# Weight products of two attentions: worked out where they are used, or ahead of everything and kept in DRAM

## The chip, the cores and the metric

The kernel runs on one core of a Trainium2 chip as one program. The metric is the device time in microseconds (us) of an execution, the median of several.

## The reference

Four layers act in turn on x (16 sequences of 128 rows, 256 wide); each has an attention over a context (16 x 128 rows, 128 wide) and a feed-forward part, each behind a layer norm and with x added back:

```python
x = x + L0_xattn(layernorm(x), ctx, pos)        # 32 heads of 8, axial rotation of q and k
x = x + L0_ffn(layernorm(x))                    # product-key experts, top 8 of 8 x 8
x = x + L1_xattn(layernorm(x), ctx, mask)       # 16 heads of 128, 8 of keys and values
x = x + L1_ffn(layernorm(x))                    # 7 experts, top 2, and a shared one
x = x + L2_xattn(layernorm(x), ctx)             # 16 heads of 16, normed q and k, two contexts
x = x + L2_ffn(layernorm(x))                    # ternary weights
x = x + L3_xattn(layernorm(x), ctx)             # 16 heads of 128, normed q and k
x = x + L3_ffn(layernorm(x))                    # block-quantized weights and activations
```

Two attentions matter here. In L1 the scores of head h are (x Wq_h)(ctx Wk_g)^T / sqrt(128), with g the group of h, and the output is the sum over heads of P_h (ctx Wv_g) Wo_h. Nothing stands between q and k but the two weights, and nothing between v and the output but two others; so Wq_h Wk_g^T (256 x 128 for each head) and Wv_g Wo_h (128 x 256) can take their places. In L3 q and k are normed, so that only Wv_h Wo_h can be merged.

## The kernel before, in words

The eight sublayers are parts 0 to 7: 0 is L0's attention, 1 its feed-forward, 2 and 3 those of L1 (with 8 and 9 for the expert tiles and the shared expert), 4 and 5 L2, 6 and 7 L3. A block is one sequence of 128 rows; each part does 16 blocks. The rows of x stay in SBUF all along. The weights of a part and its work tiles lie in one of two regions (`area[0]`, `area[1]` and `work[0]`, `work[1]`), taken in turn: `ROOM` (line 254) names for each part the one whose last block frees its memory, and loads for it wait for that.

What each engine does, and in which order, is written out by hand. `STEPS` (line 36) and `ONCE` (line 62) list the steps of each part with the number of pieces and the engines that take part; `ORDER` holds a string for each engine (T for TensorE, called PE in the profile, V for VectorE or DVE, A for ScalarE or ACT, G for GpSimd or POOL, S for the DMA queue of SyncE, SP), in which each letter is a step and its next occurrence the next block or piece; `timetable()` (line 258) turns the strings into lists. Each engine runs its list in that order, with semaphores between engines. A step on PE writes one or two of eight PSUM banks, set by `BANKS` (line 147 on); `room()` waits until the bank's last reader is through, `full` and `freed` name the semaphore counts for "written" and "read".

The steps that the change touches:

- `cA` of part 2 (PE line 1121, ACT line 1531): eight pieces of four 128x128 matmuls each, Wq_h Wk_g^T for two heads; ACT copies the bank over Wq, scaled. `cB` of part 2 (PE line 1128, ACT line 1535): eight pieces of two 128x256 matmuls, Wv_g Wo_h, copied over Wo. `cB` of part 6 (PE line 1290, ACT line 1646): the same for L3. All fp32. The weights come by `weights()` on SP (line 736) after part 0, or part 4, has ended.
- The start of part 0: x, constants, context and L0's weights come in on SP (lines 820 to 832), then eight `zero` writes of a DRAM buffer for the experts' rows (line 861) and the loads of part 1 (lines 742 on). On PE: `vp` (values, line 973), `xT` (transposes of the normed rows, lines 937 and 938), `qk` (projections, lines 958 to 961), `tqk` (transposes of the rotated q and k, line 985), `mx` and `st` (scores, the first for the row maximum, line 1011), `tq2` (second transposes, line 1019), `pv` (line 1038), `tb` (line 1048). In the trace an fp32 matmul counts as two.
- `q` and `wo` of part 2 wait for the last `cA` and `cB`, as `wo`, `tk` and `pt` of part 6 wait for its last `cB`.

Of the kernel before, what the change touches and what calls it, by code (L numbers as in the profile page):

```python
# [75 lines left out]
        "eeabaababaacadbdcdbadfdZagdbdgehhhghdcigdfhhhhdgbigdhjhhhgdkcigafdhhehhgdbigdahhhjhdkcgfadghihhdbhdgihgehhdgchjgdfkh"  # L76
        "hhhgdiibedghhacjgdhhkgfidhhhhegdbgdiahhghcgdhjhhhhfkdieigdbahgjdhkgdchghfdhhhheidgbagihhhdghjcgdkhhhhfdiiegdbghhjhdg"
        "kcgdhlhhhhfiiegdbjdgkhhgdhhcgdilhhhhedfmigdbjdgkhgdhhhcgifdhhhhlgdiehgdhjchgdhkgdfhhhhdgeiidghhcjgdhhkgdfhhhhdgeiidg"
        "hhcjdghhkdghfidhhhgdighhdjgnkhhfhhgogmhhooigienhjghhhkhghhophlmiionpjokpmpoolnqppmooppooowppnqplowpoomqpplnoowppmoop"
        "qwoppnooppwqplowompnlowpmoorpqnplopmonpoorlpooqmpnlooompxponpqppoolopxqprpomppnoooqlpopmoonolppmqppooolppxonqpopmoop"  # L80
        "pnxqppoxoppowrqppooosppxotosspqpttsssptpsttqtxsstusuxtuurvvvvsstutsrusvvtsytzuussttvvuttCusssutvvyuzvvrtussrututCsvv"
        "AuuAvvtBssytzuuBsvvsttvuurvssCuuttvrsvytvuttuzvsstsAsCuuvvyuvvBtsrttzsssAuutBvvuytzsuvvytCtuusszttyvuvvCussztuAvtruv"
        "vuAssCsyuzvvBttrtssAtutBsCusyvrtzuuBvvvsAsttystutCuzvvAuuBvvtBsssCtrtuutssCvyutzuvAvvtBussutytzuuCvvvrvAssAtytzuussB"
# [232 lines left out]
def program(nc, A, out):  # L316
    with ExitStack() as ctx:
# [385 lines left out]
        def loaded(s):  # L703
            return w_in[s], 16 * n_w[s]
# [2013 lines left out]
```

## Time and profile before

| | |
|---|---|
| time, median of 3 runs | 1970.88 us (1969.33 to 1971.13) |
| profiled execution | span 1967.4 us, 44931 instructions; its own time beside the span is not listed |
| PE busy | 1890.1 us (96%) |
| DVE busy | 1641.0 us (83%) |
| ACT busy | 1259.5 us (64%) |
| POOL busy | 769.4 us (39%) |
| HBM read, written | 115.85 MB, 96.99 MB |

The profile is of one execution. Its span runs from the first to the last recorded instruction; the time of a run is taken outside and holds a little more. Busy shares are averages over the whole program: what one stage is worth is read from the views by stretches, waits and time.

### The profile page before, as it was taken

The numbers are of one execution on the slowest core, as the hardware profiler recorded it, in microseconds if no ns is written. First come the engines' busy times: TensorE is split into PE (matmuls) and PEld (weight loads), VectorE is DVE, ScalarE is ACT, GpSimd is POOL, SyncE is SP. The second block draws the span as 40 slices with busy tenths as digits, with TensorE's granted clock in tenths as the row PEclk, the third lists the DMA queues.
The fourth block names the chain that finished last, engine by engine and source line by source line (L and its number), as shares of the span: only waits on it lengthen the run. The fifth ranks groups of instructions, "written<-read, shape, count | busy, mean of one in ns | idle before, by whom it ended". The sixth has DMA issues, their size and how long they took to land. (4 is left out here: it accounts for less than half of the span.)

```text
span 1967.4 us, 44931 instructions
## 1 busy us (share of the span) xinstructions
PE 1890.1 (96%) x15558; PEld 1505.5 (77%) x15558; DVE 1641.0 (83%) x4453; ACT 1259.5 (64%) x3210; POOL 769.4 (39%) x1122
## 2 busy tenths in 40 slices
PE   5999999999999999999799899999999999999998
PEld 3777899989988888888699777897565666566666
DVE  6888899998978998886755689886889998988897
ACT  3878888788865455554465566865676656656652
POOL 6443021000011223222102887513877666666540
PEclk8999999999999999999899999999999999999999
DMA  9500210000034433434222001016776455555540
GB/s 328 183 2 3 92 45 2 2 2 2 2 113 132 151 120 129 161 117 135 78 87 68 28 28 55 2 61 212 239 229 219 152 166 161 186 170 169 182 145 27
DMA packets 227290, 215.82 MB, mean 110 GB/s; under 512 B 25934, under 2 KB 202984, under 8 KB 226040
## 3 DMA queue, kind: packets, MB, share of 16 engines
q1 hardware_dynamic: 202648, 134.28, 22.5%
q0 software_dynamic: 24416, 78.66, 11.1%
q8 instruction: 125, 2.05, 0.4%
q14 instruction: 101, 0.83, 0.1%
HBM read 115.85 MB, written 96.99 MB: 108 GB/s over the span
## 5 line engine op out<-in xcount | busy, mean ns | idle before, releaser
L2465 POOL TENSOR_SCALAR sm<-sm 128x1 f32<-128x1 f32 x128 | 34.8, 272 | 506.1 <-DVE sm L1752 505.3
L1519 ACT ACTIVATE areaB<-i128h,workB 128x128 f16<-128x128 f16 x512 | 156.4, 393 | 0.5
L1680 ACT ACTIVATE workA<-pb,workA 128x128 f32<-128x128 f32 x256 | 113.8, 458 | 26.2 <-DVE workA L2346 25.4
L1093 PE MATMUL pb<-areaB 128*128 128x128 f32 x1024 | 124.9, 279 | 0.5 <-ACT workB L1509 0.5
L1137 PEld LDWEIGHTS pb<-xT,areaA 128*128 128x128 f32 x1024 | 119.1, 192 | 5.8 <-issue 5.1
L1093 PEld LDWEIGHTS pb<-areaB 128*128 128x128 f32 x1024 | 119.5, 194 | 2.2 <-ACT workB L1509 0.9
L1137 PE MATMUL pb<-xT,areaA 128*128 128x128 f32 x1024 | 121.0, 275 | 0.0
L1471 ACT ACTIVATE areaA<-pb 128x512 f32<-128x512 f32 x192 | 105.2, 604 | 21.9 <-PE pb L1011 21.1
L1327 PE MATMUL pb<-areaA,workA 128*128 128x256 f32 x512 | 118.6, 379 | 0.0
L1160 PE MATMUL pb<-areaA,workA 128*128 128x256 f32 x512 | 117.2, 380 | 0.0
L1327 PEld LDWEIGHTS pb<-areaA,workA 128*128 128x128 f32 x512 | 96.1, 190 | 26.4 <-issue 15.0
L2537 POOL DMA_DIRECT2D turn<-workA x64 | 36.8, 575 | 201.0 <-DVE workA L2049 192.9
L1109 PE MATMUL pb<-areaB,workB 128*128 128x256 f32 x512 | 113.9, 380 | 0.3 <-DVE workB L2013 0.3
L1546 ACT ACTIVATE workA<-workA 128x128 f32<-128x128 f32 x256 | 99.4, 392 | 19.1 <-DVE workA L2036 19.1
L1160 PEld LDWEIGHTS pb<-areaA,workA 128*128 128x128 f32 x512 | 95.3, 190 | 15.3 <-issue 3.5
L1109 PEld LDWEIGHTS pb<-areaB,workB 128*128 128x128 f32 x512 | 96.1, 190 | 13.5 <-DVE workB L2013 0.7
L1873 DVE TENSOR_REDUCE workA<-pb 128x4 f16<-128x512 f32 x128 | 82.9, 689 | 15.4 <-PE pb L1011 14.7
L2529 POOL TENSOR_TENSOR areaA<-areaA,neghalf 128x32 f32<-128x32 f32 x16 | 87.4, 5464 | 1.3
L1011 PE MATMUL pb<-workA 32*128 32x128 f16 (+2 forms) x2048 | 78.7, 251 | 7.4 <-DVE workA L1876 3.1
L2467 POOL TENSOR_TENSOR sm<-sm,neghalf 128x1 f32<-128x1 f32 x128 | 81.4, 636 | 10.7
L1313 PEld LDWEIGHTS pb<-workA 128*128 128x128 f32 x512 | 65.3, 191 | 25.7 <-issue 21.2
L1011 PEld LDWEIGHTS pb<-workA 32*128 32x128 f16 (+2 forms) x2048 | 57.6, 140 | 33.1 <-issue 27.8
(424 smaller groups left out, 5620.5 us busy)
## 6 DMA issues: line engine op xcount, KB each, us to landing
turn<-workA POOLq DMA_DIRECT2D x64, 256.0 KB, 2.5
workA<-turn SPq DMA_DIRECT2D x256, 64.0 KB, 2.1
turn3q<-workA POOLq DMA_DIRECT2D x64, 256.0 KB, 2.8
turn3k<-areaA POOLq DMA_DIRECT2D x64, 256.0 KB, 2.9
workB<-turn3q SPq DMA_DIRECT2D x256, 64.0 KB, 2.3
workA<-turn3k SPq DMA_DIRECT2D x256, 64.0 KB, 2.2
turn3p<-areaA POOLq DMA_DIRECT2D x64, 256.0 KB, 2.7
rows_in<-areaB SPq DMA_DIRECT2D x7, 2048.0 KB, 16.1
```

The source lines that it names most:

```text
L1011: m = eng.matmul(p[k][:, j * 128:(j + 1) * 128], one, two, start=True, stop=True)
L1093: m = eng.matmul(p[:, e * 128:(e + 1) * 128], w.ed[:, k, (4 * c + e) * 128:(4 * c + e + 1) * 128], xT[:, k, :], start=(k == 0), stop=(k == 1))
L1109: m = eng.matmul(p[:, 0:256], G[:, e, :], w.eu[:, e, :], start=(e == 0), stop=(e == 15))
L1137: m = eng.matmul(p[:, h * 128:(h + 1) * 128], w.wq[:, 4 * c + h, k], xT[:, k, :], start=(k == 0), stop=(k == 1))
L1160: m = eng.matmul(p[:, 0:256], u.OT[i][:, h], w.wo[:, 4 * c + h], start=(c == 0 and h == 0), stop=(c == 3 and h == 3))
L1327: m = eng.matmul(p[:, 0:256], u.OT[i][:, h], w.wo[:, 4 * c + h], start=(c == 0 and h == 0), stop=(c == 3 and h == 3))
L1471: eng.activation(u.P[n % RP], bank(s, tag, b, at)[:, :], ACT.Exp, scale=1.0 / math.sqrt(hd)).then_inc(freed(s, tag, b, at)[0], 1)
L1519: m = eng.activation(u.far[:, g], i128h[:, :], ACT.Square, bias=u.at[b % 2][:, 8 * c + g:8 * c + g + 1])
L1546: m = eng.activation(u.P[i][:, h], u.P[i][:, h], ACT.Exp, accum_out=u.den[i][:, h:h + 1], bias=u.nm[i][:, h:h + 1])
L1680: m = eng.activation(u.P[i][:, h], p[:, h * 128:(h + 1) * 128], ACT.Exp, accum_out=u.den[i][:, h:h + 1], bias=u.nb[i][:, h:h + 1], scale=u ...
L1873: eng.tensor_reduce(o[:, :, 24:25], p, AX.X, ALU.max, negate=True).then_inc(freed(s, tag, b, at)[0], 1)
L2529: eng.tensor_tensor(va, va, neghalf[:, 0:32], ALU.pow).then_inc(S["l2_rs"], 1)
```

## The change

The 24 products are worked out at the start of the program. Two new SP steps are added: `pl` loads the six weights concerned into the second regions (`early`, `e2`, `e6`: memory that part 1 uses later), nine DMAs; `ps` stores the three sets of products (2 MB each) to new DRAM tensors `prod[0]` to `prod[2]`, six DMAs. Parts 2 and 6 later load the products in place of the weights. The loads of part 1 wait for the stores of the second and third set, ACT's part 1 for those of the first. `cA` and `cB` use two PSUM banks in turn (7 and 2) where they used one. All five strings of `ORDER` are rewritten.

```diff
-    2: (("ld", 6, "S"), ("cm", 1, "G"), ("cA", 8, "TA"), ("cB", 8, "TA"), ("mb", 1, "V")),
+    2: (("ld", 5, "S"), ("cm", 1, "G"), ("cA", 8, "TA"), ("cB", 8, "TA"), ("mb", 1, "V"), ("pl", 4, "S"), ("ps", 4, "S")),
-    6: (("ld", 6, "S"), ("cB", 8, "TA")),
+    6: (("ld", 6, "S"), ("cB", 8, "TA"), ("pl", 2, "S"), ("ps", 2, "S")),
...
-        "eeabaababaacadbdcdbadfdZagdbdgehhhghdcigdfhhhhdgbigdhjhhhgdkcigafdhhehhgdbigdahhhjhdkcgfadghihhdbhdgihgehhdgchjgdfkh"
+        "eeaawwwwbwwwwxbxaxaxxxxxa66b666666cadbdcadbddafdgbdhghdhgchgadfhihhdgbdhhgeihhgdcjghfdkhZhhdhaigebiagdhcgjhhhdkigdhf"
...
-    (2, "cA"): lambda b, c: (("cA", 0),),
-    (2, "cB"): lambda b, c: (("cB", 0),),
+    (2, "cA"): lambda b, c: (("cA", (7, 2)[c % 2]),),
+    (2, "cB"): lambda b, c: (("cB", (7, 2)[c % 2]),),
...
-    (6, "cB"): lambda b, c: (("cB", 7),),
+    (6, "cB"): lambda b, c: (("cB", (7, 2)[c % 2]),),
...
+        EARLY = {4: 80, 5: 80, 7: 80}
...
+        prod = [nc.dram_tensor(f"prod_{k}", (128, 4096), F32).ap() for k in range(3)]
...
+        early = [work[1][:, 0:4096], area[1][:, 0:4096], area[1][:, 5120:9216]]
...
                 if k == 1:
+                    d.wait_ge(w_in[5], 80)
+                    d.wait_ge(w_in[7], 80)
...
                     if c < 2:
                         half = slice(2048 * c, 2048 * (c + 1))
-                        eng.dma_start(w2.wq.rearrange("p h k n -> p (h k n)")[:, half], A["wq1T"][:, half]).then_inc(w_in[2], 16)
+                        d.wait_ge(w_in[4], 80)
+                        eng.dma_start(w2.wq.rearrange("p h k n -> p (h k n)")[:, half], prod[0][:, half]).then_inc(w_in[2], 16)
...
+            def early_in(s, c):
+
+                if s == 2 and c < 2:
+                    half = slice(2048 * c, 2048 * (c + 1))
+                    eng.dma_start(early[0][:, half], A["wq1T"][:, half]).then_inc(w_in[4], 16)
+                    if c == 0:
+                        eng.dma_start(e2.wk, A["wk1T"]).then_inc(w_in[4], 16)
+                elif s == 2:
+                    j = 8 * (c - 2)
+                    eng.dma_start(e2.wo[:, j:j + 8], kp(A["L1_xattn_Wo"][128 * j:128 * (j + 8)], 8)).then_inc(w_in[5], 16)
+                    if c == 2:
+                        eng.dma_start(e2.wv, A["wv1T"]).then_inc(w_in[5], 16)
...
+            def early_out(s, c):
+
+                k = c // 2 if s == 2 else 2
+                half = slice(2048 * (c % 2), 2048 * (c % 2 + 1))
+                d.wait_ge(*freed(s, "cA" if k == 0 else "cB", 0, 4 * (c % 2) + 3))
+                eng.dma_start(prod[k][:, half], early[k][:, half]).then_inc(w_in[(4, 5, 7)[k]], 16)
...
                 if step == "cA":
-                    t.wait_ge(*loaded(2))
+                    t.wait_ge(w_in[4], 48)
...
                 elif step == "q":
-                    t.wait_ge(*freed(2, "cA", 0, 7))
+                    t.wait_ge(*loaded(2))
...
             def peer(step, b, c):
                 u = u1
+                a.wait_ge(w_in[4], 80)
...
             for s, step, b, c in order["A"]:
-                if s in ROOM:
+                if s in ROOM and step not in ("cA", "cB"):
                     a.wait_ge(*x_done(ROOM[s], NB - 1))
...
                 elif step == "tk":
                     n = 4 * b + c
-                    v.wait_ge(*freed(6, "cB", 0, 7))
                     v.wait_ge(*freed(6, "k", b, c))
```

PE at the start. Before, from the third block's qk (lines 958 to 961) to the first tqk (line 985); `pb` is a PSUM bank, `xn` and `xT` the normed rows and their transposes:

```order
L958 MATMUL pb1<-areaA,xT2 128x256
L959 MATMUL pb1<-areaA,xT2 128x256
L961 MATMUL pb1<-areaA,ctxT 128x256
L937 MATMUL pb0<-cst,xn1 128x128
L938 MATMUL pb0<-cst,xn1 128x128
L937 MATMUL pb0<-cst,xn2 128x128
L938 MATMUL pb0<-cst,xn2 128x128
L985 MATMUL pb1<-idh,workA 128x128 x8
```

The change, from the second block's transposes on (now lines 978 and 979; line 1162 is cA, line 999 qk):

```order
L978 MATMUL pb0<-cst,xn1 128x128
L979 MATMUL pb0<-cst,xn1 128x128
L1162 MATMUL pb7<-workB 128x128 x4
L1162 MATMUL pb2<-workB 128x128 x4
L1162 MATMUL pb7<-workB 128x128 x4
L1162 MATMUL pb2<-workB 128x128 x4
L999 MATMUL pb1<-areaA,xT0 128x256
L1000 MATMUL pb1<-areaA,xT0 128x256
L1002 MATMUL pb1<-areaA,ctxT 128x256
L1162 MATMUL pb7<-workB 128x128 x4
L1162 MATMUL pb2<-workB 128x128 x4
```

and the end of the products, from the third block's qk (line 1331 is cB of part 6, line 1026 tqk):

```order
L999 MATMUL pb1<-areaA,xT2 128x256
L1000 MATMUL pb1<-areaA,xT2 128x256
L1002 MATMUL pb1<-areaA,ctxT 128x256
L1331 MATMUL pb7<-areaB 128x256 x2
L1331 MATMUL pb2<-areaB 128x256 x2
L1331 MATMUL pb7<-areaB 128x256 x2
L1331 MATMUL pb2<-areaB 128x256 x2
L1331 MATMUL pb7<-areaB 128x256 x2
L1331 MATMUL pb2<-areaB 128x256 x2
L1026 MATMUL pb1<-idh,workA 128x128 x8
L1026 MATMUL pb2<-idh,workA 128x128 x8
```

The 24 products have moved in between the first transposes and the first tqk, with the qk of three blocks among them.

PE some rows later in part 0, where scores (line 1011, then 1052) and pv (line 1038, then 1079) alternate. Before:

```order
L973 MATMUL pb<-areaA,ctxT 128x256
L1038 MATMUL pb<-areaA,workA 32x128 x12
L1011 MATMUL pb<-workA 128x128 x8
L1038 MATMUL pb<-areaA,workA 32x128 x4
L1011 MATMUL pb<-workA 128x128 x8
L985 MATMUL pb<-idh,workA 128x128 x16
L1048 MATMUL pb<-cst,areaA 128x128 x4
L1011 MATMUL pb<-workA 128x128 x16
L1019 MATMUL pb<-idh,workA 128x128 x8
L1038 MATMUL pb<-areaA,workA 32x128 x16
L1011 MATMUL pb<-workA 128x128 x16
```

and the change:

```order
L1052 MATMUL pb<-workA 128x128 x8
L1079 MATMUL pb<-areaA,workA 32x128 x4
L1052 MATMUL pb<-workA 128x128 x8
L1079 MATMUL pb<-areaA,workA 32x128 x4
L1052 MATMUL pb<-workA 128x128 x8
L1079 MATMUL pb<-areaA,workA 32x128 x4
L1052 MATMUL pb<-workA 128x128 x8
L1026 MATMUL pb<-idh,workA 128x128 x16
L1079 MATMUL pb<-areaA,workA 32x128 x4
L1052 MATMUL pb<-workA 128x128 x8
```

Over part 0 the runs of score matmuls go from 82 to 91 and those of pv from 62 to 73, with as many matmuls.

SP at the start, behind the loads of part 0. Before:

```order
L828 DMA x<-in_x 128x5x256 x2
L861 DMA rows_in<-areaB 128x16x256 x5
L742 DMA areaB<-in_L_ffn_Wq 128x2x512
L743 DMA areaB<-in_keysT 128x512
L835 DMA m<-in_maskT 128x16
```

and the change (lines 835 to 847 are `pl`, line 898 is `zero`, line 854 `ps`):

```order
L865 DMA x<-in_x 128x5x256 x2
L835 DMA workB<-in_wq1T 128x2048
L837 DMA workB<-in_wk1T 128x1024
L835 DMA workB<-in_wq1T 128x2048
L840 DMA areaB<-in_L_xattn_Wo 128x8x256
L842 DMA areaB<-in_wv1T 128x1024
L840 DMA areaB<-in_L_xattn_Wo 128x8x256
L845 DMA areaB<-in_L_xattn_Wo 128x8x256
L847 DMA areaB<-in_wv3T 128x2048
L845 DMA areaB<-in_L_xattn_Wo 128x8x256
L898 DMA rows_in<-areaB 128x16x256
L854 DMA prod<-workB 128x2048
```

Nine loads stand where five zero writes stood; one zero write stands before the first store, seven behind it.

## Rows read from the trace of the kernel before

**Rows 1.** The page: busy us (share) xinstructions; one costly group (xcount | busy, mean ns | idle)

```profile
PE 1890.1 (96%) x15558; PEld 1505.5 (77%) x15558; DVE 1641.0 (83%) x4453; ACT 1259.5 (64%) x3210; POOL 769.4 (39%) x1122
...
L1471 ACT ACTIVATE areaA<-pb 128x512 f32<-128x512 f32 x192 | 105.2, 604 | 21.9 <-PE pb L1011 21.1
```

**Rows 2.** Stretches: us, busy PE, PEld, DVE, ACT, POOL, PEclk, DMA share, GB/s

```profile
0.00:50.00 50.00, 29.13 (x226) 19.00 (x227) 34.20 (x85) 16.02 (x29) 30.93 (x61) 0.90 0.97 329
50.00:100.00 50.00, 48.99 (x821) 35.88 (x818) 42.87 (x95) 40.92 (x77) 21.14 (x40) 1.00 0.52 174
10.00:20.00 10.00, 6.55 (x18) 4.08 (x19) 4.11 (x14) 4.12 (x9) 3.10 (x7) 1.00 1.06 363
40.00:50.00 10.00, 9.40 (x112) 6.07 (x113) 6.44 (x14) 6.38 (x11) 4.78 (x9) 0.67 0.94 290
250.00:500.00 250.00, 248.40 (x2708) 233.53 (x2707) 233.38 (x1019) 214.27 (x527) 20.55 (x38) 1.00 0.02 5
1340.00:1370.00 30.00, 27.25 (x196) 20.24 (x194) 19.32 (x41) 14.43 (x30) 10.41 (x19) 1.00 0.44 155
```

**Rows 3.** Waits of PE: us in total, times, longest us

```profile
PE pb L1203 <- DMA areaA<-rows_in: 9.9, 1, 9.9
...
PE pb L1290 <- DMA areaA<-in_L_xattn_Wo: 0.8, 1, 0.8
```

**Rows 4.** Timeline of SP's queue: start us, us, line op out<-in xcount

```profile
6.44 2.08 SPq L828 DMA_DIRECT2D x<-in_x  x2
8.57 25.50 SPq L861 DMA_DIRECT2D rows_in<-areaB  x5
```

**Rows 5.** DMA issues: xcount, KB each, median us to landing

```profile
x<-in_x SPq DMA_DIRECT2D x2, 640.0 KB, 9.5
```

**Rows 6.** Timeline of PE at the start: start us, us, line op [idle before <-releaser]

```profile
14.78 1.22 PE L958 MATMUL pb<-areaA,xT 128*128 128x256 f32 x2 [1.22 <-ACT xT L1412]
...
17.50 0.42 PE L937 MATMUL pb<-cst,xn 128*128 128x128 f32 x1
...
22.81 0.67 PE L958 MATMUL pb<-areaA,xT 128*128 128x256 f32 x2 [1.64 <-DVE workA L1822]
...
24.18 0.27 PE L937 MATMUL pb<-cst,xn 128*128 128x128 f32 x1
...
26.28 1.05 PE L985 MATMUL pb<-idh,workA 128*128 128x128 f16 x16 [0.76 <-POOL workA L2523]
...
40.10 1.03 PE L1019 MATMUL pb<-idh,workA 128*128 128x128 f16 x8 [2.17 <-DVE workA L1873]
```

**Rows 7.** Timeline of PE, a product of cA and one of part 6

```profile
261.65 1.06 PE L1121 MATMUL pb<-areaA 128*128 128x128 f32 x8
262.54 0.88 PE L1102 MATMUL pb<-workB 128*128 128x64 bf16 x24
...
1344.54 1.03 PE L1290 MATMUL pb<-areaA 128*128 128x256 f32 x4
1345.41 0.27 PE L937 MATMUL pb<-cst,xn 128*128 128x128 f32 x1
```

**Rows 8.** Timeline of PE, small matmuls of part 0

```profile
47.76 0.86 PE L1038 MATMUL pb<-areaA,workA 128*32 128x128 f32 x24
48.55 0.40 PE L1011 MATMUL pb<-workA 32*128 32x128 f16 x8
48.88 0.43 PE L1038 MATMUL pb<-areaA,workA 128*32 128x128 f32 x8
49.23 0.40 PE L1011 MATMUL pb<-workA 32*128 32x128 f16 x8
...
53.55 0.56 PE L1011 MATMUL pb<-workA 32*128 32x128 f16 x16
54.03 0.70 PE L958 MATMUL pb<-areaA,xT 128*128 128x256 f32 x2
```

**Rows 9.** Source line L1075 (part 1, first use of weights): ns min/median/max, first and last start

```profile
L1075 PE MATMUL pb<-areaB x256: 273/275/377, 150.2 to 490.7; 128*128 128x128 f32 x128
```

More of the change, by code:

```diff
@@ L80 @@
[L80 to L83, printed above, removed]
@@ L456, in program @@
         u1.rest = carve(32)
+        early = [work[1][:, 0:4096], area[1][:, 0:4096], area[1][:, 5120:9216]]
+        e2, e6 = Bag(), Bag()
+        e2.wq = early[0].rearrange("p (h k n) -> p h k n", h=16, k=2)
+        e2.wk = work[1][:, 4096:5120]
+        e2.wo = early[1].rearrange("p (k n) -> p k n", k=16)
+        e2.wv = area[1][:, 4096:5120]
+        e6.wo = early[2].rearrange("p (k n) -> p k n", k=16)
+        e6.wv = area[1][:, 9216:11264]
         w2, u2 = Bag(), Bag()
@@ L817, in last_weights @@
                     eng.dma_start(to, A["L3_ffn_down_w"][128 * j:128 * (j + 1)]).then_inc(S[f"x_wl{c % 2}"], 16)
+            def early_in(s, c):
[9 more added lines that the diff above has]
+                        eng.dma_start(e2.wv, A["wv1T"]).then_inc(w_in[5], 16)
+                else:
+                    j = 8 * c
+                    eng.dma_start(e6.wo[:, j:j + 8], kp(A["L3_xattn_Wo"][128 * j:128 * (j + 8)], 8)).then_inc(w_in[7], 16)
+                    if c == 0:
+                        eng.dma_start(e6.wv, A["wv3T"]).then_inc(w_in[7], 16)
+            def early_out(s, c):
[3 more added lines that the diff above has]
+                eng.dma_start(prod[k][:, half], early[k][:, half]).then_inc(w_in[(4, 5, 7)[k]], 16)
             xs = A["x"].rearrange("b t d -> t b d")
@@ L877, in sync_program @@
                     weights(s, c)
+                elif step == "pl":
+                    early_in(s, c)
+                elif step == "ps":
+                    early_out(s, c)
                 elif step == "wl":
@@ L1286, in wide_heads @@
                 if step == "cB":
[L1287 removed]
+                    t.wait_ge(w_in[7], 48)
                     p = room(6, "cB", 0, c)
                     for h in range(2):
[L1290 to L1291 removed]
+                        m = eng.matmul(p[:, h * 256:(h + 1) * 256], e6.wv[:, (2 * c + h) * 128:(2 * c + h + 1) * 128],
+                                       e6.wo[:, 2 * c + h], start=True, stop=True)
                     m.then_inc(full(6, "cB", 0, c)[0], 1)
@@ L1530, in grouped_heads @@
                     a.wait_ge(*full(2, "cA", 0, c))
-                    eng.activation(w2.wq[:, 2 * c:2 * c + 2].rearrange("p h k n -> p (h k n)"), bank(2, "cA", 0, c)[:, :], ACT.Copy,
+                    eng.activation(e2.wq[:, 2 * c:2 * c + 2].rearrange("p h k n -> p (h k n)"), bank(2, "cA", 0, c)[:, :], ACT.Copy,
                                    scale=1.0 / math.sqrt(128.0)).then_inc(freed(2, "cA", 0, c)[0], 1)
@@ L1534, in grouped_heads @@
                     a.wait_ge(*full(2, "cB", 0, c))
-                    eng.copy(w2.wo[:, 2 * c:2 * c + 2].rearrange("p k n -> p (k n)"), bank(2, "cB", 0, c)[:, :]
+                    eng.copy(e2.wo[:, 2 * c:2 * c + 2].rearrange("p k n -> p (k n)"), bank(2, "cB", 0, c)[:, :]
                              ).then_inc(freed(2, "cB", 0, c)[0], 1)
@@ L1645, in wide_heads @@
                     a.wait_ge(*full(6, "cB", 0, c))
-                    eng.copy(w6.wo[:, 2 * c:2 * c + 2].rearrange("p k n -> p (k n)"), bank(6, "cB", 0, c)[:, :]
+                    eng.copy(e6.wo[:, 2 * c:2 * c + 2].rearrange("p k n -> p (k n)"), bank(6, "cB", 0, c)[:, :]
                              ).then_inc(freed(6, "cB", 0, c)[0], 1)
```

153 lines of the change are left out of this document (75 added, 78 removed).

## The prediction

> **What bounds the kernel now.** I read the page's busy shares first: TensorE (PE) is busy for 1890.1 us, 96% of the span [rows 1]. So nearly everywhere the time is the length of PE's own row of work, and a microsecond taken off it there is a microsecond off the end, unless a neighbour becomes the bound. The table by stretches gives the two places that matter here. From 0 to 50 us PE works 29.13 us of 50 (48.99 in the next 50) while the DMA engines are busy 97% of the time at 329 GB/s; from 250 to 500 us, where the products of part 2 now run, PE works 248.40 us of 250 and DVE 233.38 [rows 2]. The waits show what is left elsewhere: one of 9.9 us for an expert's rows, 0.8 us for Wo in part 6 [rows 3]. Then I followed the start on SP and on PE, since the whole change begins there [rows 4 to 6].
>
> **What moves, and what it costs at the start.** Twenty-four product steps (8 cA, 8 cB, 8 cB of part 6) now stand on PE ahead of the first rotated transposes of block 0 (tqk), which start at 26.28 us before [rows 6]. The order excerpt of PE shows three loads of q and k projections (qk) and three pairs of transposes between them, nothing else.
>
> Their weights are nine DMAs, 8.39 MB, behind x on SP. SP reaches that place at 8.57 us; the last two parts of x are issued from 6.44 to 8.5 us, take 9.5 us each to land [rows 4, 5], and so the engines are free of what was asked for earlier at about 17 us. At the 363 GB/s of the stretch 10 to 20 us [rows 2] the first set (Wq and Wk of part 2, 2.62 MB) needs 7.2 us more and is there at 24.2; the second (2.62 MB) at 31.4, the third (3.15 MB) at 40.1. At the 290 GB/s of 40 to 50 us [rows 2] these would be 26.0, 35.1 and 45.9. PE has nothing to do between its first transposes (some 15 us) and 24.2.
>
> From 24.2: a cA step (four matmuls, eight passes in the trace) took 0.89 us from its start to that of the next work, 261.65 to 262.54; a cB step 0.87, 1344.54 to 1345.41 [rows 7]. So 8 x 0.89 + 16 x 0.87 = 21.1 us at full clock. After the idle stretch the clock will be at the lower of its two levels (1.2 of 2.4 GHz) first, as it was at 14.78, where a block's qk took 2.72 us to the next row (17.50) against 1.37 at 22.81 [rows 6]. The price of one such dip I take from 40 to 50 us, where the granted clock was 0.67 on average, a third of 10 us [rows 2]: +3.0. The three qk between the products add 4.1 (3 x 1.37), the transposes 0.7, waits for copies some 0.9. ACT copies each product out of PSUM; a 128x512 copy takes 0.604 us [rows 1], less than a step of PE, and two banks alternate, so that this is hidden; were it not, 24 times a fraction of 0.3 us would come on top, at most 7. Sum: tqk of block 0 at 24.2 + 21.1 + 3.0 + 4.1 + 0.7 + 0.9 = 54.0, **27.7 us later** than before (range 51 to 57).
>
> **What comes back behind it.** The ramp that followed tqk before was poor: PE waited 2.17 us for DVE before 40.10 [rows 6], and the clock fell to 0.67 [rows 2]. Now DVE has the norms and rotations of several blocks done, as it kept on while PE did products. Not all goes: the chain scores, maximum, second transposes, exponent of block 0 stays as long. Ends: −1 (only the order's slack) and −5 (the 3.3 us of clock and most of 2.17); I take **−2.5**, nearer the poor end, since the chain itself is what PE waited for. The Trainium skill ("TensorE: Matmul & The Clock Gate", Part 1: The HAM clock gate) says that the throttled level is the default and that activity releases it. The rows at 14.78 and 22.81 agree; by that rule some 30 us of unbroken products would leave the clock high for the ramp, and the sum would come out by the −5 end, that is 2.5 lower.
>
> **What is removed later.** PE loses 8 x 0.89 + 8 x 0.87 in part 1, where the first runs at 261.65, and 8 x 0.87 at the start of part 6, about 1344 [rows 7]: **−21.1**. In part 1 PE is busy 99.4% [rows 2], so that I take it whole. But DVE has 233.38 of those 250 us [rows 2]; with up to 14 us less on PE the two stand within 1 us of one another. End: 0 to +4 not saved; I take 0. In part 6 PE waits 0.8 us for Wo [rows 3], and that wait goes: **−0.8**. From 1340 to 1370 us PE is busy 27.25 of 30 [rows 2]; some products there may have filled holes and leave a wait behind, 0 to +3.5; I take 0.
>
> **Moved rows in part 0.** The new order of PE cuts the small matmuls of part 0 finer. Runs of score matmuls (mx, st) go from 82 to 91, those of pv from 62 to 73, by the order of both kernels. Eight score matmuls took 0.33 us (48.55 to 48.88), sixteen in a row 0.48 (53.55 to 54.03): 0.18 lost for every pair that is cut, 9 of them 1.6. A single group of pv took 0.35 (48.88 to 49.23), three in a row 0.79 (47.76 to 48.55): 0.12 each, 11 of them 1.3 [rows 8]. **+2.9**; it is nothing if these changes of tile hide under weight loads elsewhere.
>
> **What costs nothing, and its cover.** SP now waits for products before its stores, and behind the first wait stand seven zero writes, all stores and the loads of part 1, which wait for the stores besides. The kernel before moved 25 MB in its first 100 us (329 and 174 GB/s over 50 us each [rows 2]); with 8.39 MB of loads and 6.29 MB of stores that is 40 MB, at 329 GB/s done by about 121 us. Part 1 first needs its weights at 150.2, some 26 us later by then [rows 9]: covered; without the cover each microsecond counts. ACT's wait for the cA stores in part 1, and the loads of products for parts 2 and 6 (1 MB less than before in part 6), lie far behind their data. The rest of the order (thousands of places on all engines) can't be priced row by row: −6 to +6, I take 0.
>
> **Sum.** +27.7 − 2.5 − 21.1 + 2.9 − 0.8 = **+6.2**. It is made against the profiled execution, span 1967.4, which stands 3.5 under the median of the runs shown, 1970.88; I add it to the median: 1977.1. One bound for all: 0.2%, 3.9 us, is about what a measurement of this kernel tells from no change.
>
> **The rivals.**
> - *The start is dearer than what is given back* (the forecast): 1977.1, own range 1974.8 to 1986 by the ends above. Chance 0.45.
> - *It comes out even*: the ramp keeps its clock (−5 in place of −2.5) and the cuts in part 0 cost nothing (0 for +2.9): +0.8, 1971.7. For it: the clock rows; against it: PE waited for DVE and not for the clock at 40.10 [rows 6]. Chance 0.25.
> - *Faster, since the products fall into the hole of the start*: PE is idle 20.9 of the first 50 us [rows 2]. If the first weights land by the end of PE's first work, at 14, and the clock is up, tqk starts at 54.0 − 10.2 − 3.0 = 40.8, and the sum is −7.0: 1963.9. It decides at tqk before 47.8 us (6.2 sooner than 54.0). For it: PE has room there. Against it: the same rows show DMA at 97%, and the 9.5 us of x [rows 5]. The Trainium skill ("DMA: Bandwidth & Descriptors", Queues, rings and completion order) says that each DMA engine takes up the descriptors of a ring in their order; by that rule the weights cannot pass x, and this case falls to nothing; the 9.5 us agree with such a line. Chance 0.12.
> - *Faster, since the new order removes another wait*: the 9.9 us of the expert tile [rows 3], with the warm ramp: 1977.1 − 9.9 − 2.5 = 1964.7. For it: the order of the router's tail on DVE was changed. Against it: the gather's chain of DMAs is as long as before. Chance 0.13.
> - *The clock stays low through the products*: 18 us more (21.1 less the 3.0 counted): 1995. Against it: it rose within the first 22 us before [rows 6]. Chance 0.05.
>
> **How the numbers follow.** Faster 0.12 + 0.13 = 0.25; same 0.25; slower 0.45 + 0.05 = 0.50. The time is that of the forecast, 1977.1. The range runs from 1963, which takes in both faster cases, to 1988, the forecast's upper end with 2 more for what the order may cost; the low clock case and tails stay out.
>
> **What would show it.** tqk of block 0 at 51 to 57 us; the first product at 23 to 27; products of 0.9 us each after a slow start; no product after 60 us; PE's total of products unchanged; the distance from tqk to the first tq2 a little under the 13.8 us of before; the stretch 250 to 500 still 99% PE, and part 2 reached about as late as before plus 15 less 14. The prediction is wrong if tqk starts before 47.8 us, if PE in part 1 waits for DVE by more than 4 us, or if part 1 waits for its weights at the start.

## The result, and the profile after

The changed kernel took 1989.65 us (1988.82 to 1992.29, 4 runs) against 1970.84 for the kernel before: 1.0098 times as long, 95% interval 1.0078 to 1.0117, or +18.8 us. The forecast was +6.2, with a range up to 1988. The profiled execution has a span of 1987.0 us, 19.6 more than before. PE is busy for as large a share as before; the row answers to [rows 1]:

```profile
span 1987.0 us, 44960 instructions
...
PE 1898.4 (96%) x15558; PEld 1501.5 (76%) x15558; DVE 1643.9 (83%) x4453; ACT 1248.9 (63%) x3206; POOL 773.6 (39%) x1122
```

As many matmuls as before, and PE is busy 8.3 us longer with them. The timeline of PE at the start answers to [rows 6] (line 1014 is vp, 1162 cA, 1331 cB of part 6, 1026 tqk):

```profile
22.55 1.22 PE L1014 MATMUL pb<-areaA,ctxT 128*128 128x256 f32 x2 [13.77 <-ACT workA L1504]
...
25.99 5.47 PE L1162 MATMUL pb<-workB 128*128 128x128 f32 x32
...
32.59 3.80 PE L1162 MATMUL pb<-workB 128*128 128x128 f32 x32
...
48.52 5.50 PE L1331 MATMUL pb<-areaB 128*128 128x256 f32 x24
53.86 0.61 PE L1026 MATMUL pb<-idh,workA 128*128 128x128 f16 x8
```

The first four cA take 5.47 us, the next four 3.80. The difference of 1.7 us is put down to the low clock: these lengths say so, as the trace has no record of the granted clock before 29.5 us. tqk starts at 53.86, 27.6 later than before.

**Where the rest went** shows when the two traces are laid side by side. I summed PE's matmuls in order of time, each with the mean distance to the next one that its line has in the kernel before (long gaps cut off), products left out. At a moment of the kernel before, the table gives how many us later another kernel has done the same sum. A curve that is flat over a stretch says that nothing changed there. Jumps of 1.5 to 3 us near 550 to 600 and 1100 to 1150 come and go between executions, with stretches of low granted clock (e11_cut has both, at 0.83 from 585 to 595 us and 0.79 from 1120 to 1140, and nothing of it differs there), so that single entries hold to about 3 us. The last column stands about 1 us above the difference of the spans.

| us of before | 30 | 60 | 200 | 260 | 600 | 965 | 1340 | 1370 | 1400 | 1750 | 1966 |
|---|---|---|---|---|---|---|---|---|---|---|---|
| the change | 26.7 | 28.3 | 35.5 | 32.9 | 17.8 | 13.8 | 9.8 | 12.5 | 11.2 | 14.5 | 20.6 |
| e1_old_order | 22.0 | 20.7 | 21.6 | 21.5 | 12.0 | 11.4 | 11.4 | 11.2 | 10.2 | 10.2 | 12.2 |
| e2_tail_old | 27.4 | 28.8 | 36.0 | 31.8 | 16.4 | 13.3 | 24.5 | 25.9 | 24.7 | 23.9 | 24.3 |
| e3_l3_back | 11.6 | 11.1 | 10.9 | 11.0 | 3.9 | 3.6 | 5.5 | 5.0 | 5.2 | 3.5 | 3.8 |
| e4_no_l3 | -0.8 | -1.6 | -1.7 | -1.6 | -1.7 | -1.5 | -1.4 | 0.1 | 1.1 | 1.8 | 3.3 |
| e5_part0_old | 25.3 | 24.3 | 33.7 | 30.7 | 15.3 | 10.6 | 7.7 | 9.2 | 8.7 | 12.2 | 19.3 |
| e7_tail4_new | 22.2 | 23.0 | 23.4 | 22.4 | 13.9 | 13.8 | 12.9 | 13.5 | 14.4 | 33.7 | 40.5 |
| e9_ahead_fixed | 2.1 | 5.0 | 6.1 | 5.1 | -2.7 | -2.3 | -2.1 | -2.3 | -2.2 | -2.4 | -1.5 |
| e11_cut | 0.6 | 2.9 | 5.8 | 4.5 | 6.1 | 6.4 | 8.0 | 8.3 | 9.5 | 9.1 | 9.3 |

The change pays 28.3 us at the start, 7.2 more in part 0, gets back 17.7 up to 600 us and 8.0 more up to 1340, and then loses 10.8 in parts 6 and 7, where the forecast had it gain 7.8. Between 1340 and 1360 its curve does fall, from 9.8 to 5.5, as the products are gone (that of e1_old_order from 11.4 to 7.9); by 1370 both have lost it again.

Stretches of the same work: before (columns as in [rows 2]) part 0 without its ends, and a late stretch of parts 6 and 7:

```profile
50.00:180.00 130.00, 128.70 (x2198) 95.12 (x2196) 110.20 (x239) 106.80 (x200) 55.86 (x107) 1.00 0.21 69
180.00:200.00 20.00, 19.34 (x327) 14.66 (x326) 17.52 (x60) 15.40 (x29) 3.23 (x9) 1.00 0.01 3
...
1750.00:1900.00 150.00, 149.42 (x575) 94.26 (x574) 134.19 (x248) 92.96 (x230) 87.50 (x132) 1.00 0.55 172
```

and after, with the ramp of part 6 as third row:

```profile
78.00:212.30 134.30, 130.57 (x2151) 93.31 (x2151) 106.91 (x232) 104.68 (x195) 52.56 (x101) 1.00 0.26 87
212.30:235.50 23.20, 21.44 (x372) 15.63 (x371) 18.98 (x62) 17.98 (x34) 2.85 (x7) 1.00 0.01 2
1365.00:1385.00 20.00, 12.45 (x28) 5.28 (x26) 10.02 (x20) 4.84 (x9) 9.12 (x15) 0.83 0.74 252
1764.50:1921.50 157.00, 152.73 (x576) 93.41 (x575) 140.51 (x250) 90.78 (x222) 95.64 (x138) 1.00 0.54 171
```

In part 0 the 7.5 us more split into 4.0 of busy time (130.57 + 21.44 against 128.70 + 19.34) and 3.5 of waits. Late in parts 6 and 7 the 7.0 us more are 3.3 of busy time and 3.7 of waits. And at the ramp of part 6 PE works only 12.45 us of 20, at a granted clock of 0.83. Waits of PE after (us in total, times, longest), the second in part 0 alone, from 78 to 235.5 us:

```profile
PE pb L1345 <- DVE workA L2361: 8.1, 7, 3.4
...
PE pb L1052 <- DVE workA L1915: 2.7, 4, 1.4
...
PE pb L1244 <- DMA areaA<-rows_in: 1.2, 2, 0.8
```

The first was 0.6 us before: k projections of part 6 (line 1345) wait for the bank that DVE frees. The last answers to the 9.9 us of [rows 3]: of that wait 1.2 is left. DVE in its turn waits for POOL there (4.1 us before, 16.1 after):

```profile
DVE workA L2319 <- POOL workA L2571: 4.1, 8, 0.8
```

```profile
DVE workA L2361 <- POOL workA L2611: 16.1, 15, 2.8
```

PE at the ramp of part 6 after (line 978 is a transpose):

```profile
1371.44 1.12 PE L1345 MATMUL pb<-areaA,ctxT 128*128 128x512 f32 x2 [1.13 <-DVE workA L2361]
1374.56 0.45 PE L978 MATMUL pb<-cst,xn 128*128 128x128 f32 x1 [1.99 <-ACT workA L1695]
...
1381.68 2.08 PE L1345 MATMUL pb<-areaA,ctxT 128*128 128x512 f32 x2 [3.39 <-DVE workA L2361]
```

Before, between 1342 and 1363 us, L3's eight products stood between these steps, one at a time.

### The profile page after: what moved, and what is told of

Read it like the earlier page. It is cut to its first block, busy times and chain, and to the rows that moved or that the text cites. A ratio compares the mean times of both kernels' runs of the same rounds, so it can differ in the third digit from the quotient of the medians.

```text
span 1987.0 us, 44960 instructions
## 1 busy us (share of the span) xinstructions
PE 1898.4 (96%) x15558; PEld 1501.5 (76%) x15558; DVE 1643.9 (83%) x4453; ACT 1248.9 (63%) x3206; POOL 773.6 (39%) x1122
## 3 DMA queue, kind: packets, MB, share of 16 engines
q1 hardware_dynamic: 204376, 146.86, 23.9%
## 4 chain that ended last, share of the span: by engine, by line
PE 68%; DVE 13%; POOL 7%; issue 6%; ACT 3%; DMA 2%; SPq 1%; DVEq 0%; POOLq 0%; ACTq 0%
PE pb L1201 6%; PE pb L1134 6%; PE pb L1178 6%; PE pb L1150 5%; PE pb L1079 3%; PE pb L1052 3%; PE pb L1186 3%; PE pb L1193 3%; PE pb L1368 2%; PE pb L1143 2%; PE pb L1312 2%; PE pb L1407 2%; PE pb L1261 2%; PE pb L1252 2%; PE pb L1116 1%
## 5 line engine op out<-in xcount | busy, mean ns | idle before, releaser
L1201 PE MATMUL pb<-areaA,workA 128*128 128x256 f32 x512 | 120.3, 381 | 0.0
L1368 PE MATMUL pb<-areaA,workA 128*128 128x256 f32 x512 | 120.1, 380 | 0.2 <-ACT workA L1713 0.2
L1368 PEld LDWEIGHTS pb<-areaA,workA 128*128 128x128 f32 x512 | 95.5, 190 | 26.6 <-issue 13.8
L1150 PEld LDWEIGHTS pb<-areaB,workB 128*128 128x128 f32 x512 | 96.0, 190 | 12.5
L1915 DVE TENSOR_REDUCE workA<-pb 128x4 f16<-128x512 f32 x128 | 83.8, 691 | 21.1 <-PE pb L1052 20.6
L2605 POOL TENSOR_TENSOR workA<-workA 128x512 f32<-128x512 f32 x64 | 69.2, 1081 | 44.8 <-DVE workA L2391 44.4
```

The costliest lines, as they stand in the source:

```text
L1150: m = eng.matmul(p[:, 0:256], G[:, e, :], w.eu[:, e, :], start=(e == 0), stop=(e == 15))
L1201: m = eng.matmul(p[:, 0:256], u.OT[i][:, h], w.wo[:, 4 * c + h], start=(c == 0 and h == 0), stop=(c == 3 and h == 3))
L1368: m = eng.matmul(p[:, 0:256], u.OT[i][:, h], w.wo[:, 4 * c + h], start=(c == 0 and h == 0), stop=(c == 3 and h == 3))
L1915: eng.tensor_reduce(o[:, :, 24:25], p, AX.X, ALU.max, negate=True).then_inc(freed(s, tag, b, at)[0], 1)
```

## The experiments

Two theories of the 18.6 us that parts 6 and 7 missed. F: L3's products had been filler, work that PE did while the chain of part 6's first norms and loads ran; taken out, they leave a hole. O: the rewritten order of the late parts loses the time by itself. The old order is built by taking the lists of the kernel before and setting the moved steps into them. Each ratio is against executions of the kernel before from the same session, with medians of 1972.14 to 1972.77 us.

**e1_old_order.** All five strings of the kernel before, the products in one piece ahead of the first tqk (the edit in words, PE alone).

```diff
 T: ... xT4 xT5
+   cA0-7 cB0-7 (part 2), cB0-7 (part 6)
    tqk0 xT6 mx0 ...
```

> All 24 products early as in the change, but every engine in the order of the kernel before (products put on PE right ahead of the first tqk, behind three qk). Both theories: tqk of block 0 at 48 to 51 us (+22 to +25), part 0 without the creep of 7 us, -14 in part 1. Theory F (L3's products were filler for the ramp of part 6, so that taking them out saves little): about 0 to -1 in part 6, 1978 to 1982 us. Theory O (it is the rewritten order of parts 5 to 7 that loses the time): -7.8 in part 6, 1970 to 1973 us.

Measured: 1981.29 us (1978.34 to 1983.66), ratio 1.0044 (1.0029 to 1.0058). In the table: +22 at the start, level through part 0, -9.6 from 200 to 600, -0.2 from 1340 to 1370, about level behind. That is F: out of the old order L3's 7 us bring nothing. The timeline shows most of the reason, at the ramp of part 6 (line 1387 is mp, the first work on part 7's weights, `qw`):

```profile
1377.85 1.97 PE L1387 MATMUL pb<-cst,areaB 128*128 128x128 f32 x8 [5.40 <-DMA areaB<-qw]
```

and the same step in the kernel before:

```profile
1368.36 1.09 PE L1341 MATMUL pb<-cst,areaB 128*128 128x128 f32 x8 [2.00 <-DMA areaB<-qw]
```

These weights can only be loaded once part 5 has freed their memory; PE waits 5.40 us for them, where it waited 2.00 before. The products moved away, the DMA did not. (1.7 us more are a wait for DVE.) Two more things show. The saving in part 1 is not whole: of 14.1 us only 9.6 came, for the stretch of 250 us behind 270 now has

```profile
270.00:520.00 250.00, 246.54 (x2714) 231.43 (x2711) 238.78 (x1045) 215.37 (x531) 20.23 (x38) 1.00 0.01 2
```

with DVE at 238.78 where it was 233.38 [rows 2], and among the waits of PE between 270 and 620 us stand DVE's:

```profile
PE pb L1155 <- DVE workB L2060: 1.5, 1, 1.5
PE pb L1155 <- DVE x L1814: 1.2, 2, 0.9
```

And the order of before has its tqk 4.7 us sooner than the change: its three qk are done before the weights land, and the products stand in one piece and run at full clock from the first:

```profile
27.32 7.48 PE L1167 MATMUL pb<-workB 128*128 128x128 f32 x64
34.69 7.38 PE L1174 MATMUL pb<-areaB 128*128 128x256 f32 x32
41.97 7.38 PE L1336 MATMUL pb<-areaB 128*128 128x256 f32 x32
49.19 0.61 PE L1031 MATMUL pb<-idh,workA 128*128 128x128 f16 x8
```

**e2_tail_old.** The change, parts 5, 6 and 7 in the order of before (L3's products stay early).

```diff
-    parts 5, 6, 7 of T, V, A, G, S: as in the change
+    parts 5, 6, 7 of T, V, A, G, S: as in the kernel before
```

> The change with parts 5, 6 and 7 put back into the order of before on every engine (without L3's products, which stay early). F: the holes at the ramp of part 6 stay, at most the 7 us of creep late in parts 6 and 7 go: 1982 to 1988 us. O: 12 to 20 us come back: 1970 to 1977 us.

Measured: 1991.38 us, ratio 1.0097 (1.0081 to 1.0112), outside what either theory said. The table tells more than the total: where the two orders meet, between 1080 and 1340, the splice loses 11 us; but from 1340 to the end the curve is flat (24.5 to 24.3), where the change lost 10.8. So taking L3's products out brings nothing in this order either (F), and the loss on top goes with the rewritten order (O). Both are at work.

**e3_l3_back.** As e1, but L3's products stay in part 6 (the edit against e1).

```diff
-                    t.wait_ge(w_in[7], 48)
+                    t.wait_ge(*loaded(6))
```

> Order of before everywhere; only part 2's sixteen products early, L3's products where they were before. Start: tqk of block 0 at 41 to 44 us (+15 to +17), -1 in the ramp, -14 in part 1, nothing in part 6: 1971 to 1974 us by both theories. Above 1976 the saving in part 1 is not whole (DVE has taken over there); below 1969 the start is cheaper than thought.

Measured: 1975.21 us, ratio 1.0012 (1.0000 to 1.0025). tqk of block 0 starts at 38.83, sooner than expected:

```profile
24.19 7.48 PE L1166 MATMUL pb<-workB 128*128 128x128 f32 x64
...
38.83 0.61 PE L1030 MATMUL pb<-idh,workA 128*128 128x128 f16 x8
```

At full clock from the first product: PE had come from qk and transposes without a long stop. Part 2's products alone pay 10.9 and get 7.0 back up to 600 us; parts 6 and 7 gain and lose little (5.5 at 1340, 3.8 at the end). Against e1 this is what moving L3's products costs.

**e4_no_l3.** The kernel before without L3's products; the output projection takes Wo itself, so that Wv Wo is left out of the computation.

```diff
     elif step == "wo":
-        t.wait_ge(*freed(6, "cB", 0, 7))
+        t.wait_ge(*loaded(6))
```

> The kernel before with L3's eight products left out altogether (the output projection takes Wo itself), nothing put in their place. F: their 7 us of PE were filler, the time hardly moves: 1969 to 1973 us. O: the 7.0 us and the 0.8 us wait come off: 1962 to 1964 us.

Measured: 1970.06 us, ratio 0.9995 (0.9982 to 1.0009). Seven us of PE work gone, and no gain seen (the interval leaves room for 3.5 us at most): F by itself, with no other move. PE stands still for `qw`:

```profile
1366.89 1.97 PE L1346 MATMUL pb<-cst,areaB 128*128 128x128 f32 x8 [5.45 <-DMA areaB<-qw]
```

and the eight matmuls behind it take 1.97 us against 1.09 before, at the lower level of the clock. They start 1.5 us sooner than before (1366.89 against 1368.36), but this execution was 1.4 us ahead at 1340 already.

**e5_part0_old.** The change with part 0's steps in the order of before.

```diff
-    part 0 of T, V, A, G: as in the change
+    part 0 of T, V, A, G: as in the kernel before
```

> The change with the steps of part 0 put back into the order of before on every engine; the products at the start and all other parts stay as in the change. Theory F2 (the finer cut of part 0's small matmuls and the waits for DVE that came with it cost the 7 us by which part 0 falls behind between 60 and 200 us): 5 to 8 us less than the change, ratio to the kernel before 1.006 to 1.007, about 1982 to 1985 us. Rival (the creep comes from the late start: DMA still busy, engines out of step): no more than 2 us less, 1987 to 1990 us.

Measured: 1987.47 us, ratio 1.0087 (1.0066 to 1.0108): about 2 us less, the rival's number. But the curve does not bear the rival out: it is level (24.3 to 24.4 at 60 to 80 us, 32.7 to 32.8 at 120 to 180) but for one step of 7 us between 100 and 120, where PE waits 4.1 us for DVE at a place at which the two orders meet. The total decides nothing; that part 0 is level in the old order is seen in e1.

**e6_tail4_old and e7_tail4_new.** Blocks 4 to 15 of parts 6 and 7 exchanged between the change (e6) and e1 (e7).

```diff
-    e6: blocks 4 to 15 of parts 6, 7 as in the change
+    e6: blocks 4 to 15 of parts 6, 7 as in the kernel before
-    e7: blocks 4 to 15 of parts 6, 7 as in the kernel before
+    e7: blocks 4 to 15 of parts 6, 7 as in the change
```

> The change with blocks 4 to 15 of parts 6 and 7 in the order of before (blocks 0 to 3, where the holes of the ramp are, stay as in the change). If the 8 us by which these parts fall behind after 1400 us are the new order's: 6 to 9 us less than the change, 1981 to 1984 us. If they come from the lost products (pipeline left out of step by the ramp): no more than 2 us less, 1987 to 1990 us.

> e1_old_order with blocks 4 to 15 of parts 6 and 7 in the order of the change, the counterpart of e6. If that order loses time by itself: 6 to 9 us more than e1_old_order, ratio to the kernel before 1.007 to 1.009, 1985 to 1989 us. If not: as e1_old_order within 2 us, 1978 to 1982 us.

Measured: 2013.41 us, ratio 1.0208 (1.0191 to 1.0225), and 2009.70 us, ratio 1.0185 (1.0167 to 1.0204). Both totals are spoilt by the splice, which costs 14 to 26 us before 1500. Behind it the curves can be read: in e7, where the order of the change now runs on another base, the delay grows from 33.7 at 1750 to 40.5 at the end, as in the change (14.5 to 20.6); in e6 the order of before holds 50.0 at 1750 and 50.6 at the end. The stretch behind 1750 that took 150 us before and 157 in the change takes as long in e6 and e7 with the order that each has there:

```profile
1799.50:1949.70 150.20, 149.66 (x575) 94.08 (x575) 134.82 (x248) 93.33 (x230) 88.75 (x132) 1.00 0.55 173
1783.60:1940.90 157.30, 152.71 (x575) 93.40 (x574) 140.65 (x251) 91.23 (x224) 95.80 (x138) 1.00 0.54 170
```

So the late loss goes with the order, not with the lost products.

**e8_in_holes, e9_ahead_fixed and e10_ramp.** Can the start be had for less? Part 2's products one or two at a time among the first projections and behind tqk, the first weights asked for ahead of most of x.

```diff
+            early_in(2, 0)
+            early_in(2, 1)
             for j in range(1, 4):
                 lo, hi = x_part[j]
+                if j == 2:
+                    early_in(2, 2)
+                    early_in(2, 3)
```

> Part 2's sixteen products early, one or two at a time in the places of the start where PE waits (cA between the first projections and transposes, cB behind tqk of block 0), their weights asked for ahead of x of blocks 2 to 15; order of before otherwise, L3's products where they were before. If products in holes are nearly free: +2 to +5 at the end of the ramp, -8 to -10 in part 1 as in e3_l3_back: 1963 to 1968 us, ratio 0.996 to 0.999. If DVE, whose x then comes later, or the chain through it takes the room: +8 or more at the ramp's end, 1970 to 1975 us.

Measured: 1978.50 us, ratio 1.0029 (1.0018 to 1.0040), its trace from an execution of 1972.38; +15.1 at the end of the ramp. The rival holds: DVE waits for x of block 6, which now stands behind a second 2.62 MB of weights, and the norms of all later blocks stand behind that on DVE. Its row:

```profile
28.98 0.43 DVE L1801 BATCH_NORM_STATS2 sm<-x 128x6 f32<-128x256 f32 x1 [7.55 <-DMA x<-in_x]
```

e9 asks for the second set one part of x later (the edit against e8):

```diff
-                if j == 2:
+                if j == 3:
```

> e8_in_holes with the second set of weights asked for behind x of blocks 6 to 10 (in e8 DVE waited 7.5 us for that part of x). If that wait was all: tqk of block 0 at about 31 us, +7 to +8 at the ramp's end, -10 to -11.5 in part 1: 1966 to 1969 us on the scale of 1970.8, ratio 0.997 to 0.999. If the wait moves to another part of x or to the weights: +11 or more at the ramp's end, 1971 to 1975 us.

Measured: 1967.82 us, ratio 0.9989 (0.9976 to 1.0002). tqk of block 0 starts at 28.71, 2.4 us later than before; +5.0 at 60 us, +6.1 by the end of part 0, -8.8 from there to 600. It is the best of the versions, but its gain of 0.1% can't be told from none.

> Part 2's sixteen products early with their weights asked for behind all of x, as in the change, and the products spread from the third qk on over the ramp of part 0 (before and behind tqk of block 0), old order, L3's products where they were before. If a product in the ramp costs a third of its length, as the cB of e8_in_holes did (+2.7 us for 7 us of them): +6 to +8 at the ramp's end, -10 to -11.5 in part 1, ratio 0.997 to 0.999. If their weights are late: as e3_l3_back, +10 at the ramp's end, ratio 1.000 to 1.002.

Measured for e10 (weights behind all of x again; cA from the third qk on, cB behind the second tqk): 1973.56 us, ratio 1.0007 (0.9991 to 1.0022). Its curve is at 12.7 by the end of the ramp, for 14.1 us of products, and PE waits for none of their weights: in this ramp, too, a product costs most of its length.

**e11_cut.** The price of the finer cut, alone: ten swaps on PE in part 0 of the kernel before.

```diff
-    ... pv pv mx mx ...
+    ... pv mx pv mx ...
```

> The kernel before with ten pairs of neighbours swapped on PE alone in part 0 (a pv with the score matmul next to it), so that runs of score matmuls go from 82 to 92 and those of pv from 62 to 72, about as many cuts as in the change; nothing else moves. If a cut costs what the rows of the prediction say (0.18 and 0.12 us): +3.0 us by the end of part 0. At the 4.0 us that PE was busier for in the change: +4. If cuts are hidden: within 0.5 us. In the total 1 to 4 us more, ratio 1.000 to 1.002.

Measured: 1975.33 us, ratio 1.0018 (1.0002 to 1.0034). From 1.9 at 50 us to 5.8 at 200: 3.9 us for 20 more runs, 0.2 each; 1.3 of it comes back until 260. Of the 3.9, 2.7 are busy time of PE and 1.2 idle time, as the same work shows (148.04 of 150 before):

```profile
51.90:205.80 153.90, 150.76 (x2523) 109.64 (x2521) 128.30 (x299) 122.66 (x228) 58.95 (x114) 1.00 0.16 53
```

## Why the prediction came out wrong, step by step

- **The start** came out: tqk forecast at 54.0 (51 to 57), measured 53.86. That it came out to 0.2 us is luck: the first product started at 25.99 and not at 24.2, and from there to tqk it took 27.9 us and not 29.8 (the slow clock 1.7 for 3.0, waits next to nothing for 0.9). The prediction read the low level at 14.78 from lengths as well; the 1.00 that [rows 2] prints for 10 to 20 us says nothing of it, as that trace records the clock from 19.3 us on. PE also waited 13.77 us there for ACT; e3, with the same first loads and without that wait, starts its products at 24.19, so that no more than 1.8 us of it counted.
- **The ramp** gave nothing back: forecast -2.5, measured from 27.6 at tqk to 28.3 at 60 us of before. The first tq2 did come 12.1 us behind tqk, where it was 13.8, but that was lost again. From 70 to 80 us the granted clock was 0.63, as low as before [rows 2]:

```profile
60.00:70.00 10.00, 6.83 (x76) 4.96 (x74) 8.70 (x18) 4.66 (x7) 3.50 (x8) 0.85 1.01 414
70.00:80.00 10.00, 9.90 (x121) 5.92 (x120) 7.24 (x14) 6.30 (x12) 4.36 (x7) 0.63 0.97 303
```

  The ramp waits for its own chain (PE 6.83 us of 10 in the first row), and the clock falls behind that, with 28 us of products ahead of it as without them. The rule of the Trainium skill that was weighed there ("TensorE: Matmul & The Clock Gate", Part 1: The HAM clock gate: throttled by default, released by activity) agrees with the products themselves (5.47 us for the first four, 3.80 for the next); the inference that 30 us of products would carry the clock through the ramp, and with it the case that comes out even, fell.
- **Part 0**: +2.9 forecast, 7.2 measured. The cuts were a term of the right kind and size: e11, with as many, costs 2.7 us of busy time and 1.2 of idle time. The change has 4.0 more busy time, of which 1.3 are therefore not accounted for, and 3.5 us of waits for DVE and ACT, which the sum left out; e1 is level here, so that both came with the new interleaving. The Trainium skill ("TensorEngine Tiling (Array Packing)", Tiling Modes) says that a change of the array's tiling mode drains TensorE; score and pv matmuls use different shapes (32x128 and 128x32), and the 0.2 us for each change in e11 agrees.
- **Part 1**: -14.1 taken whole. In the old order it was 9.6 (e1), 7.0 (e3) and 8.8 (e9), so that 4.5 to 7.1 us were not saved where the prediction stated 0 to +4. PE's new waits for DVE fit that, but they are 3 us, and entries hold to about 3. The new order got 17.7 between 200 and 600 us, so here the rewriting helped.
- **600 to 1340**: 0 forecast, -8.0 measured. The wait of 9.9 us for the expert's rows fell to 1.2, which is the rival that was given 0.13; but around it the same work took only 2.5 us less (first row before, second after): PE's idle time fell from 12.45 us to 7.67 and no further, as PE now waits for ACT there:

```profile
900.00:965.00 65.00, 52.55 (x333) 44.95 (x332) 44.00 (x146) 27.42 (x77) 18.94 (x30) 0.92 0.34 105
916.30:978.80 62.50, 54.83 (x327) 46.01 (x327) 43.28 (x150) 25.82 (x69) 17.51 (x29) 0.95 0.31 94
...
PE pb L1230 <- ACT workB L1645: 3.4, 1, 3.4
```

  Another 4.0 us came behind 965, where the granted clock was 0.96 from 1080 to 1120 us and 0.98 from 1160 to 1240 before, and 1.00 at the same work after. Why it stayed up is open.
- **Part 6: the step that failed.** "some products there may have filled holes and leave a wait behind, 0 to +3.5; I take 0." The 7.0 us of products had filled a hole: e4 takes them out alone, and the time is 0.9995 of what it was (0.9982 to 1.0009). The row that hinted at it stood in the prediction [rows 2]: 27.25 busy of 30 right where the products were, with an engine that was otherwise at 99%; 2.00 of these 2.75 us idle are the wait for `qw` right behind the last product. The bound of 3.5 counted half of them; the right question was when the DMA of `qw` lands and when DVE frees the first bank, since with these fixed in time work ahead of them is free.
- **The order of the late parts**: "−6 to +6, I take 0". It cost +2.7 at the ramp of part 6 beyond the lost saving (within what an entry holds to) and +8.1 from 1370 to the end. Between 1764.5 and 1921.5 us most of PE's waits have one source, which e7 shows again (1.8, 1.2 and 4.5 us) and e6 does not (DVE waits 1.7 us for POOL there, as before): two steps on PE wait for DVE's scaling of the keys, and that waits for POOL. The last line is the kernel before, from 1750 to 1900:

```profile
PE pb L1345 <- DVE workA L2361: 1.8, 2, 1.2
PE pb L1390 <- DVE workA L2361: 1.1, 2, 0.7
DVE workA L2361 <- POOL workA L2611: 4.5, 4, 2.2
...
DVE workA L2319 <- POOL workA L2571: 1.7, 3, 0.8
```

Sum of the measured: 28.3 + 7.2 - 17.7 - 8.0 + 2.7 + 8.1 = 20.6, of which 19.6 stand in the spans. The sign and the reason given for it (the start costs more than is given back) came out; the size did not, by 10.5 us at the ramp of part 6 (filler and order), 8.1 for the late order, 4.3 for part 0 and 3.1 for the ramp of part 0, less the 11.6 that the new order brought between 200 and 1340. The prediction's own ends, added (57 for 54, −1 for −2.5, +4 in part 1, +3.5 in part 6), come to 1989.1 and not to its 1986, and of the ±6 for the order its range took in 2. That 1989.1 lies near the measured time is luck, since large misses of both signs cancel. Which of the many swaps makes the late parts slower stays open: orders mixed block by block lost more at the splice than there was to find.

## What to carry to other kernels

Work of an engine that is busy 99% of the time is not always on the path: where it stands between the end of one stage and the first result of the next, it may be the only thing to do, and taking it out moves the wait and not the end. Before you price a removal, ask what the engine would do next and when that is ready; leaving the work out altogether is a quick test of the most that can come of it. Work that is moved to a start that is bound by loads needs its own loads, and on one queue these stand ahead of something else.

## What the runs showed that I had not expected

After 28 us of products almost without a gap the granted clock was at 0.85 from 60 to 70 us and at 0.63 from 70 to 80, in a ramp whose longest stop was 1.5 us, for DVE. In e9, whose products stand in the ramp itself, PE is busy for 8.60 to 9.17 us of every 10 from 20 to 60 us, and the granted clock is 1.00 throughout. A stop at the ramp of part 6 cost more than its length, as the matmuls behind it ran at the low level; this is the stretch in e4 behind 1360 us, 22.50 us of work in 30 at 0.89 of the clock:

```profile
1360.00:1390.00 30.00, 22.50 (x88) 13.45 (x87) 21.88 (x44) 18.14 (x47) 22.91 (x40) 0.89 0.73 248
```

And orders that run well by themselves lost 7 to 26 us where they were joined; it seems that each is in step with itself only.
